# Two graph-attention layers: joining the halves of an accumulator on TensorE instead of GpSimd

## The edit

At every turn of the first layer (m < G) the matmul against `pairs_ident` takes the place of the transpose; its result is 128x64 per tile, in the upper half of the bank. `keep_attended` copies 256 columns in place of 512, and `attend` loses its addition of the halves.

```diff
@@ attend (GpSimd)
                 pool.wait_ge(attended_made, g + 1)
-                pool.tensor_tensor(tmp_b[:, :, :], attended[:, g % 2, :, 0:F],
-                                   attended[:, g % 2, :, F:], ALU.add).then_inc(pool_step, 1)
-                steps[0] += 1
                 pool.wait_ge(den_made, g + 1)
-                pool.wait_ge(pool_step, steps[0])
                 pool.wait_ge(rests_made, g + 1)
-                mine(pool.tensor_tensor(tmp_b[:, :, :], tmp_b[:, :, :], wide(dens[:, 2, :]), ALU.mult))
+                mine(pool.tensor_tensor(tmp_b[:, :, :], attended[:, g % 2, :, 0:F],
+                                        wide(dens[:, 2, :]), ALU.mult))
@@ keep_attended (ScalarE)
-                nc.scalar.copy(attended[:, m % 2, :, :], by_tile(acc[m % 2][:, :])
-                               ).then_inc(attended_made, 1)
+                nc.scalar.copy(attended[:, m % 2, :, 0:F], turned(m)).then_inc(attended_made, 1)
@@ turn (TensorE)
-                if m == G - 1:
+                if m == 0:
                     pe.wait_ge(turners_made, 1)
                 for t in range(GT):
-                    if m < G - 1:
-                        last = pe.transpose(by_tile(acc[m % 2][:, :])[:, t, :], acc_sb[:, t, :],
-                                            ident[:, :])
-                    else:
-                        last = pe.matmul(turned(m)[:, t, :], acc_sb[:, t, :],
-                                         pairs_ident[:, :] if m == G - 1 else w1T_sb,
-                                         start=True, stop=True)
+                    last = pe.matmul(turned(m)[:, t, :], acc_sb[:, t, :],
+                                     pairs_ident[:, :] if m < G else w1T_sb,
+                                     start=True, stop=True)
```

## The computation

```
def gat0(x, E, adj, W, a):           # first layer; E: entity embeddings, 4096 x 64
    s = (x @ W) @ a1[:, None] + ((E @ W) @ a2)[None, :]
    att = softmax(where(adj > 0, leaky_relu(s, 0.2), -9e15), axis=1)
    return elu(att @ E + x)
def gat1(h, adj, W, a):              # second layer
    Wh = h @ W.T
    s = (Wh @ a1)[:, None] + (Wh @ a2)[None, :]
    att = softmax(where(adj > 0, leaky_relu(s, 0.2), -9e15), axis=1)
    return elu(att @ Wh)
x = layernorm(x + gat0(x, ...))      # 4096 x 64, f32
x = layernorm(x + gat1(x, adj, ...))
```

## The kernel as it stood

| | us |
|---|---|
| time, median of 3 runs | 348.79 (346.94 to 348.92) |
| span of the profiled execution, slowest core | 347.3 |
| spans of the eight cores | 342.7 to 347.3 |
| PE busy | 309.8 (89%) |
| DVE busy | 279.1 (80%) |
| ACT busy | 220.8 (64%) |
| POOL busy | 141.0 (41%) |

### One profiled run, no edit

How to read it: one execution, slowest core, us unless ns; L and a number is a source line. 1 busy time by engine, 2 the same in 40 slices (tenths; PEclk the granted TensorE clock), 3 DMA queues, 4 the chain that set the end, 5 groups by cost and what they waited for, 6 DMA issues and landing times.

```text
span 347.3 us, 5674 instructions; the slowest of 8 cores (342.7 to 347.3 us)
## 1 busy us (share of the span) xinstructions
PE 309.8 (89%) x1948; PEld 91.0 (26%) x1948; DVE 279.1 (80%) x562; ACT 220.8 (64%) x435; POOL 141.0 (41%) x202
## 2 busy tenths in 40 slices
PE   3254779989999999999999999999999999999990
PEld 2011322322222222222222222223222222422340
DVE  2682268479988899989989998998999989889725
ACT  0020067638777678877867877786798777676730
POOL 8870000031133831864492286429227831724001
PEclk9999969989999999999999999999999999999997
DMA  8999999999999997699499789940000000000000
GB/s 174 182 166 165 183 188 172 175 189 172 176 169 170 166 175 131 120 177 166 93 164 173 147 123 169 161 96 2 1 3 0 0 2 0 2 2 0 2 0 15
DMA packets 6490, 37.95 MB, mean 109 GB/s; under 512 B 746, under 2 KB 1150, under 8 KB 2238
## 3 DMA queue, kind: packets, MB, share of 16 engines
q0 software_dynamic: 4608, 33.56, 57.0%
q1 hardware_dynamic: 1854, 4.04, 5.4%
HBM read 71.01 MB, written 0.14 MB: 205 GB/s over the span
## 4 chain that ended last, share of the span: by engine, by line
PE 59%; DVE 12%; issue 10%; DMA 10%; ACT 4%; POOL 4%; POOLq 0%; ACTq 0%; DVEq 0%
PE acc L1367 27%; PE sums L1380 13%; DMA edges<-in_adj_dram 10%; DVE score L951 9%; PE score L1346 8%; PE sums L1313 3%; ACT probs L601 2%; PE acc L1337 2%; POOL values L466 2%; PE acc L1313 1%; PE acc L1323 1%; PE acc L1401 1%; DVE logs L877 1%; POOL edges L394 1%; PE acc L1453 0%
## 5 line engine op out<-in xcount | busy, mean ns | idle before, releaser
L951 DVE SCALAR_TENSOR_TENSOR score<-s_row,nd_col,edges 128x512 f32<-128x512 f32 x288 | 225.0, 821 | 25.2 <-ACT probs L601 22.6
L601 ACT ACTIVATE probs<-score,d_col 128x512 f32<-128x512 f32 x288 | 182.6, 689 | 61.7 <-PE score L1346 61.7
L1367 PE MATMUL acc<-probs,values 128*64 128x512 f32 x576 | 142.1, 612 | 0.0
L1380 PE MATMUL sums<-probs,den_ones 128*9 128x512 f32 x576 | 71.0, 606 | 0.0
L1346 PE MATMUL score<-u_rows,ones_b 32*128 32x512 bf16 x288 | 51.1, 389 | 6.8 <-DVE score L951 5.2
L1367 PEld LDWEIGHTS acc<-probs,values 128*64 128x64 f32 x576 | 35.4, 137 | 59.4 <-issue 47.6
L394 POOL DMA_DIRECT2D edges<-in_adj_dram x32 | 18.0, 574 | 71.8 <-DVE score L951 71.0
L1346 PEld LDWEIGHTS score<-u_rows,ones_b 32*128 32x128 bf16 x288 | 12.9, 91 | 82.8 <-DVE score L951 59.2
L1313 PE MATMUL sums<-edges,guard_weights 128*8 128x512 bf16 x192 | 14.3, 419 | 8.0 <-DMA edges<-in_adj_dram 7.4
L660 ACT COPY sums_sb<-sums 128x512 f32<-128x512 f32 x11 | 6.5, 591 | 23.0 <-PE sums L1313 20.1
L1380 PEld LDWEIGHTS sums<-probs,den_ones 128*9 128x9 f32 x576 | 12.0, 90 | 29.8 <-issue 29.7
(11 more groups left out here) (211 smaller groups left out, 272.3 us busy)
## 6 DMA issues: line engine op xcount, KB each, us to landing
edges<-in_adj_dram POOLq DMA_DIRECT2D x32, 1024.0 KB, 27.5
s_row<-far_rows_dram SPq DMA_DIRECT2D x5, 256.0 KB, 5.9
values<-in_entities_dram SPq DMA_DIRECT2D x1, 1024.0 KB, 7.8
x<-in_nodes_dram SPq DMA_DIRECT2D x1, 640.0 KB, 18.1
nodes_T_sb<-in_nodes_T_dram SPq DMA_DIRECT2D x3, 128.0 KB, 12.2
x<-in_nodes_dram SPq DMA_DIRECT2D x1, 256.0 KB, 11.1
x<-in_nodes_dram SPq DMA_DIRECT2D x1, 128.0 KB, 18.9
out_dram<-values SPq DMA_DIRECT2D x1, 128.0 KB, 1.7
```

The lines of the kernel that those rows point to most:

```text
L601: nc.scalar.activation(probs[:, k % PROBS, :], score[k % BANKS][:, :], ACT.Exp, bias=d_col[:, layer_of(n), jt:jt + 1], scale=BIG).then_inc ...
L951: dve.scalar_tensor_tensor(out=score[k % BANKS][:, :], in0=s_row[:, n % 2, :], scalar=nd8_col[:, layer_of(n), jt:jt + 1], in1=edges[:, edg ...
L1367: ins = pe.matmul(acc[m % 2][h:h + HALF, :], values[layer_of(n)][:, jt, :], probs[:, k % PROBS, :], start=k < first_step(m) + 2, stop=k >= ...
L1380: last = pe.matmul(sums[q * QUAD:q * QUAD + WINDOWS + 1, :], den_ones[:, :], probs[:, (b * QUADS + q) % PROBS, :], start=b * QUADS == firs ...
```

## A guess before measuring

The prediction took the chain of waits to run through TensorE at the middle groups' turns: +2.7 us for longer turns, less 0.7 us given back, net +2.0 us, so 350.8 us, range 348.0 to 353.2.

## Timing with the edit

New time over old: 1.0057, so slower.

| | before | after |
|---|---|---|
| median of 20 runs, us | 348.39 (346.94 to 352.64) | 350.53 (349.46 to 354.85) |
| ratio to before, 95% interval | | 1.0057 (1.0045 to 1.0070) |
| profiled execution: span of the slowest core, us | 347.3 | 348.8 |
| spans of the eight cores, us | 342.7 to 347.3 | 345.0 to 348.8 |
| PE busy, us | 309.8 | 312.0 |

The account below looks back on a forecast made before the run.

Parts of the forecast that it names:

- The turn gets 0.45 us longer, and this delays the scores.: First layer's middle turns: two-pass f32 products hold TensorE 1.04 us against 0.59, 0.45 us more per turn, delaying VectorE's scores.
- In five groups the 0.45 us counts in full, in the two whose guard sums come late it counts by half: 2.7 us.: First-layer turns: 2.25 us for five groups charged in full, 0.45 us for two charged half, sum +2.7 us.
- GpSimd's addition is slack, since the product behind it waits for the denominators.: The removed GpSimd addition takes 1.01 us; the product behind it waits 21.4 us in all, so it ends early anyway.
- ScalarE's copy gets 0.17 us shorter, and little of that counts.: ScalarE's copy falls from 586 towards 418 ns, about 0.17 us a group; afterwards it only waits for the guard sums.
- Less contention between GpSimd and VectorE and a little ScalarE time give back 0.1 us a group, 0.7 us.: In the first layer's groups, less contention and some ScalarE time that counts take back 0.1 us a group, 0.7 us.

## Afterwards

### Why the prediction came out

The prediction was 350.8 us, 2.0 us slower; the kernel took 350.53 us, 0.57% slower. The main cause is the one it named: the four f32 products against the stacked identity hold TensorE for 1.03 us at each turn, where four transposes held it for 0.59 us, and the turn lies in the chain of waits. With the product alone, ScalarE's full copy kept and a somewhat shorter GpSimd addition (0.70 us in place of 1.01) left in its place, the kernel took 1.0059 times the time before; the change as a whole 1.0057.

- *The turn gets 0.45 us longer, and this delays the scores.* Right. With the turn at 0.22 us (in bf16), 0.59 us (transposes, no addition) and 1.03 us (the change) the turns of the middle groups are 29.73, 30.10 and 30.54 us apart.
- *In five groups the 0.45 us counts in full, in the two whose guard sums come late it counts by half: 2.7 us.* The sum held, the split did not. It counted in full at six turns, the first late one too (32.54 us before, 32.99 us after, from that turn to the next), which makes 2.7 us; and it counted for nothing at the seventh. There the spacing to the last group's turn is 32.78 us with the product and 32.76 us with transposes in a kernel that is otherwise like the change, so TensorE's loss is made up within that group.
- *GpSimd's addition is slack, since the product behind it waits for the denominators.* Right for that wait: the product now waits 39.2 us for them in place of 21.4. What it left out is the scores beside the addition: in the two groups where it started 0.07 us behind three of VectorE's scores, it took 1.27 us, and they took 2.56 us in place of 2.15 to 2.33.
- *ScalarE's copy gets 0.17 us shorter, and little of that counts.* It got 0.21 us shorter (586 to 372 ns) and counted for nothing in the middle groups: with transposes, the short copy and no addition no group is shorter than the shortest of before, 30.10 us.
- *Less contention between GpSimd and VectorE and a little ScalarE time give back 0.1 us a group, 0.7 us.* The size was near, the spread was wrong. Nothing came back evenly. Three groups of before were 0.31 us too long. In these GpSimd's addition of x started just ahead of VectorE's subtraction, which then took 0.77 us in place of 0.22, and the row sum behind it came 0.3 us later. Two of the three lost that; the last group gained 0.17 us. That is 0.8 us in three places. What set the order right in the two is not separated. With transposes and no addition they were put right. They were put right, too, with the matmul and an addition kept, but that addition took 0.61 us there; and with a wait that pins the order in the kernel before, but there the addition of the halves took 0.73 us. No run keeps its 1.27 us, so whether the removed addition was the cause stays open.

So the result is six times 0.45 us, less two times 0.31 us, less 0.2 us, about 1.9 us. That the total came so close is partly luck: one late turn was charged too little, the other too much, and a saving that was spread evenly over the groups came in three of them.

What stays open: how much of the 0.45 us is the second instruction of each f32 product and how much its heavier weight load (the bf16 turn removed both); what sets the order of GpSimd and VectorE, above all in the sixth of the seven stretches between turns, where GpSimd came first in the kernel before, in the kernel after and in every run but the one that pins the order; and how the last group makes up for the longer turn.

### What to carry to other kernels

An addition moved from an engine with slack to the engine that bounds the kernel is not free because it rides along with an operation that is there anyway: here the turn got longer by 0.45 us, and this counted in full in six groups of seven. Count the instructions on the bounding engine, not only the operations saved elsewhere, and price the form: the same product in bf16, which rounds the accumulator, made the turn shorter than the f32 transposes, 0.22 us, and with it the changed kernel took 0.991 times the time before. Read the time between repeats of a loop from one trace before timing: here it agrees to within 0.04 us across the cores, but for the first one, while whole runs scatter by about a per cent. And where repeats alternate between two lengths, look for two engines that take turns at coming first; such a gain may go with a small shift of phase (here from 0.05 us behind to 0.04 us ahead), and is credited to the removed operation only when a run shows that nothing else brings it.

### What the runs showed of the hardware

An f32 product of a 128x128 block with 64 columns stands as two matmul instructions, and each takes 1.03 / 8 = 0.13 us in the stream; an f32 transpose of the same block to 128 columns stands as one and takes 0.59 / 4 = 0.15 us; a bf16 product with 64 columns stands as one and takes 0.22 / 4 = 0.055 us. Halving the columns did not make up for the second instruction. The weight loads took 191, 140 and 97 ns on average.

In the kernel before, VectorE's 128x16 subtraction took 0.22 us when it started 0.04 us ahead of a GpSimd addition and 0.77 or 0.78 us when it started 0.03 to 0.05 us behind it; with that went 0.92 or 1.73 us for the addition that followed on GpSimd, and 0.31 us for the whole group. A GpSimd addition of 128x256 values took 0.73 us when it started 0.28 us ahead of three VectorE scores, which then took 2.33 us, and 1.27 us when it started 0.07 us behind them, and they 2.56 us.
